# Reordering inside a six-stage transformer kernel: where the gate, the search totals and the attention projections stand in the instruction streams

### Which function is being tuned?

```python
x = x + 0.5 * L0_ffn(ln(x))    # 8 experts, sigmoid gates, top 2, exact gelu
x = x + L0_attn(ln(x))         # 16 heads of 8, causal
x = x + 0.5 * L0_ffn(ln(x))
x = x + 0.5 * L1_ffn(ln(x))    # "mix": 8 experts, softmax gate on a second layer norm
x = x + L1_attn(ln(x))         # 16 heads of 64, causal
x = x + 0.5 * L1_ffn(ln(x))

def L1_ffn(x):
    h = (x - mean) * rsqrt(var + 1e-5) * ln_gamma + ln_beta   # the gate's own norm
    probs = softmax(h @ Wr + br)
    # expert 0 has clean weights; experts 1 to 7 share one perturbed copy:
    # the top 5% of |w| suppressed, the bottom 5% amplified, by thresholds of sorted |w|
    pre = x @ W1s + b1s
    y = gelu(pre) @ W2s + b2s
    return sum_e probs[e] * y[e]
```

### What was edited?

In a mix stage the gate's transposes and logits move from between the first hidden units into unit 1 and unit 2 of the loop, on TensorE; ScalarE's parts follow two units later; the transposes of the gate weights and their product with the output biases stand one unit later. GpSimd's last weight split waits for the gate's norm. The first search's totals start at unit 4 instead of 5. In the first attention the six later projections stand four maxima apart, their subtraction two places behind, 17 maxima precede the first score instead of 15, ScalarE takes over the copy of V from VectorE, and the exponential's table is loaded at the stage's start.

```diff
@@ ffn_tensor
             hidden(0)
-            if gate:
-                gate[0]()
             hidden(1)
-            if gate:
-                gate[1]()
             for n in range(units):
...
                 if search is not None:
                     search(n, 1)
+                if gate and 0 < n <= len(gate):
+                    gate[n - 1]()
                 bias(n)
                 outputs(n)
@@ ffn_scalar
-                if n < len(gate):
-                    gate[n]()
+                if 2 <= n < 2 + len(gate):
+                    gate[n - 2]()
@@ bias_plan
-            return record(gates=(3,) * tk.chunks, keep=(5,) * tk.chunks, outer=(5,) * tk.chunks, add=(7,) * tk.chunks)
+            return record(gates=(4,) * tk.chunks, keep=(5,) * tk.chunks, outer=(6,) * tk.chunks, add=(7,) * tk.chunks)
@@ first attention
-        MAX_AHEAD, MAX_RATE = NF + 6, (NF + 1) / NF
+        MAX_AHEAD, MAX_RATE = NF + 8, (NF + 1) / NF
-        PROJECT = {at_: (1 + i_ // 2, i_ % 2) for i_, at_ in enumerate((0, 3, 6, 9, 13, 17))}
+        PROJECT = {at_: (1 + i_ // 2, i_ % 2) for i_, at_ in enumerate((0, 4, 8, 12, 16, 20))}
@@ attn0_tensor (also in the loop over scores)
-                if k - 1 in PROJECT:
-                    subtract(*PROJECT[k - 1])
+                if k - 2 in PROJECT:
+                    subtract(*PROJECT[k - 2])
@@ attn0_scalar
+            def keep_v():
+                act.wait_ge(n.v, 1)
+                act.wait_ge(const.vone, 2)
+                nc.scalar.activation(v0[:, :, :, 0:DH0],
+                                     psum[:, 4:6, :].rearrange("p b (t h c) -> p (b t) h c", t=TPC, h=H),
+                                     ACT.Copy).then_inc(n.vs, 1)
...
+            nc.scalar.activation(table[:, :], ident[:, 0:1], ACT.Exp)
             act.wait_ge(load.rows, 16)
             high(0, WQ)
             parts(0, WQ)
+            keep_v()
             for k in range(MAX_AHEAD):
                 if k in PROJECT:
                     high(*PROJECT[k])
-                    parts(*PROJECT[k])
-            nc.scalar.activation(table[:, :], ident[:, 0:1], ACT.Exp)
+                if k - 2 in PROJECT:
+                    parts(*PROJECT[k - 2])
             for v in range(ITEMS):
                 probs(v)
                 for k in max_items(v):
                     if k in PROJECT:
                         high(*PROJECT[k])
-                    if k - 1 in PROJECT and k - 1 >= MAX_AHEAD:
-                        parts(*PROJECT[k - 1])
+                    if k - 2 in PROJECT:
+                        parts(*PROJECT[k - 2])
@@ attn0_vector: keep_v taken out of first_keys
@@ search
-        FIRST_TOTAL = (5, 1)
+        FIRST_TOTAL = (4, 1)
@@ attn1_weights_gpsimd
                 pool.wait_ge(n.wload, 16 * (j + 1 + j // 3))
+                if j == 3:
+                    pool.wait_ge(*normed)
@@ gpsimd
-            attn1_weights_gpsimd(pool, tn1)
+            attn1_weights_gpsimd(pool, tn1, (mix[0].n2.u, mix[0].n2.u0 + T))
```

More of the change, by code:

```diff
@@ L1036, in attn0_vector @@
         def attn0_vector(dve, n):
[L1038 to L1043, removed]
             def first_keys():
@@ L1047, in first_keys @@
                 nc.vector.tensor_copy(tmp0[:, WK, :], slots[WK]).then_inc(n.hik, 1)
-                keep_v()
                 dve.wait_ge(n.sub, 2)
@@ L1450, in attn1_weights_sync, with attn1_weights_gpsimd @@
             sp.dma_start(A1.bv, a["bv"].partition_broadcast(P)).then_inc(load.a1, 16)
-        def attn1_weights_gpsimd(pool, n):
+        def attn1_weights_gpsimd(pool, n, normed):
             for j in range(4):
```

### Where does the old version spend its time?

How to read it: one execution, slowest core, us unless ns; L and a number is a source line. 1 busy time by engine, 2 the same in 40 slices (tenths; PEclk the granted TensorE clock), 3 DMA queues, 4 the chain that set the end, 5 groups by cost and what they waited for, 6 DMA issues and landing times.

```text
span 593.1 us, 10095 instructions; the slowest of 8 cores (581.1 to 593.1 us)
## 1 busy us (share of the span) xinstructions
PE 490.0 (83%) x3960; PEld 318.1 (54%) x3960; DVE 358.0 (60%) x979; ACT 298.5 (50%) x436; POOL 126.6 (21%) x177
## 2 busy tenths in 40 slices
PE   1999999966767877888869999999459976869857
PEld 0678777753222223232347787788237832546736
DVE  5736475665677688772285577531951468688562
ACT  1556456621366566667427656543134123747824
POOL 5211170000001222222100000039340043547300
PEclk9999999986897799997959999999658987879997
DMA  8622221100000000000000111000300004022000
GB/s 213 194 71 72 72 90 36 57 26 25 1 2 0 2 2 1 1 3 1 1 0 2 46 41 50 8 10 1 80 18 2 1 0 107 1 55 55 3 1 9
DMA packets 12225, 20.19 MB, mean 34 GB/s; under 512 B 3209, under 2 KB 5906, under 8 KB 12050
## 3 DMA queue, kind: packets, MB, share of 16 engines
q1 hardware_dynamic: 12178, 19.55, 11.5%
HBM read 12.04 MB, written 4.33 MB: 28 GB/s over the span
## 4 chain that ended last, share of the span: by engine, by line
PE 69%; DVE 17%; ACT 8%; issue 3%; DMA 2%; SPq 0%; ACTq 0%; DVEq 0%
PE psum L474 22%; PE psum L286 8%; PE psum L287 7%; PE psum L288 7%; PE psum L892 6%; ACT arena L993 3%; PE psum L847 2%; DVE mx L1819 2%; PE psum L872 2%; DVE mx L1064 2%; DVE bn L309 1%; PE psum L344 1%; DVE arena L329 1%; DVE x L543 1%; PE psum L878 1%
## 5 line engine op out<-in xcount | busy, mean ns | idle before, releaser
L474 PE MATMUL psum<-ws,arena 128*128 128x128 f32 x1024 | 128.1, 279 | 0.4 <-DVE x L543 0.2
L474 PEld LDWEIGHTS psum<-ws,arena 128*128 128x128 f32 x1024 | 123.1, 193 | 7.3 <-issue 2.2
L512 ACT ACTIVATE arena<-psum,b 128x1024 f32<-128x1024 f32 (+1 forms) x80 | 83.5, 1047 | 81.1 <-PE psum L288 81.0
L1064 DVE TENSOR_REDUCE mx<-psum 128x8 f32<-128x1024 f32 x72 | 85.9, 1220 | 27.8 <-PE psum L872 14.9
L993 ACT ACTIVATE arena<-psum 128x1024 f32<-128x1024 f32 x72 | 71.5, 1025 | 35.2 <-PE psum L847 34.7
L543 DVE SCALAR_TENSOR_TENSOR x<-psum,gw,x 128x128 f32<-128x128 f32 x144 | 39.1, 342 | 40.6 <-PE psum L474 39.9
L1033 POOL TENSOR_SCALAR_AFFINE_SELECT arena<-arena 128x256 f32<-128x256 f32 x64 | 26.1, 408 | 174.6 <-ACT arena L993 174.6
L286 PE MATMUL psum<-uH,ws 128*128 128x512 f16 x128 | 50.4, 394 | 0.0
L287 PE MATMUL psum<-uH,ws 128*128 128x512 f16 x128 | 50.1, 392 | 0.0
L288 PE MATMUL psum<-uL,ws 128*128 128x512 f16 x128 | 50.0, 391 | 0.0
L1200 DVE TENSOR_TENSOR below<-psum,rank 128x4 f32<-128x4 f32 x31 | 5.0, 162 | 62.6 <-PE psum L1266 61.7
(11 more groups left out here) (301 smaller groups left out, 970.5 us busy)
## 6 DMA issues: line engine op xcount, KB each, us to landing
kept<-ws SPq DMA_DIRECT2D x8, 512.0 KB, 4.1
ws<-kept SPq DMA_DIRECT2D x8, 512.0 KB, 3.7
arena<-arena SPq DMA_DIRECT2D x24, 128.0 KB, 2.4
arena<-in_W SPq DMA_DIRECT2D x8, 256.0 KB, 5.2
ws<-in_W SPq DMA_DIRECT2D x8, 256.0 KB, 4.6
arena<-in_PJ SPq DMA_DIRECT2D x2, 512.0 KB, 5.8
x<-in_x SPq DMA_DIRECT2D x1, 512.0 KB, 3.9
arena<-mrow SPq DMA_DIRECT2D x20, 2.0 KB
```

What stands on the lines that cost most here:

```text
L474: m = nc.tensor.matmul(b[:, t * D:(t + 1) * D], fh[:, n % HB, r], wo[:, w], start=q == 0 and t == 0, stop=q == FC - 1 and t == tk.per_chun ...
L512: nc.scalar.activation(dst, pre, func, bias=bias).then_inc(f.act, 1)
L1064: nc.vector.reduce_max(mx0[:, b % 2, :, at:at + 3 * step + 1:step], o_.rearrange("p (j s n) -> p j s n", j=2, n=P), AX_X).then_inc(n.mxd, 1)
```

### What were the times without the change?

| What | Value |
|---|---|
| Time, median of 3 runs | 590.13 us (588.03 to 627.7) |
| Profiled execution's own time; its span | 594.85 us; 593.1 us |
| Spans of the eight cores | 581.1 to 593.1 us |
| PE busy | 490.0 us (83%) |
| DVE busy | 358.0 us (60%) |
| ACT busy | 298.5 us (50%) |
| POOL busy | 126.6 us (21%) |
| Chain that ended last | PE 69%, DVE 17%, ACT 8%, issue 3%, DMA 2% |

### What happened to the run time?

Change in run time: -1.3%.

The changed kernel took 581.32 us (median of 4 runs, 579.67 to 585.28); the kernel before, 591.93 us (4 runs, 588.03 to 627.7, one of them disturbed and left out of the ratio). The ratio is 0.9869 with a 95% interval of 0.9829 to 0.991: faster by 1.3%, where 2.3% was forecast.

The account below looks back on a forecast made before the run. Where the change acts, TensorE was taken to idle at stage openings, waiting for VectorE, ScalarE or its own order. Terms of 8, 2, 2 and 2 us sum to 14: 590.1 to about 576.5 us, range 569 to 584.

Parts of the forecast that it names:

- First mix stage: First mix stage: GpSimd out of the second norm's stretch and useful matmuls ahead of the gate's transposes save 8 us.
- 4.9 plus 2 to 3: First mix stage: about 4.9 us from taking GpSimd out of the norm's stretch, some 2 to 3 from filling remaining idle time.
- Last mix stage: Last mix stage: same order without the GpSimd collision; 2 us, since ScalarE's table change still stalls later units.
- First attention: First attention: table load off the chain and projections every four maxima, less two more maxima before the first score; 2 us.
- Search: First expert stage: last total some 3 us sooner against TensorE's 3.07 us wait, but VectorE combines an expert there; 2 us.
- the likeliest case: Whole kernel: faster by over 2%, chance 0.58, against 0.40 for within 2% and 0.02 for slower by over 2%.

### Why was the prediction right on the mix stages and wrong on the attention?

The measured cause first: the 1.3% come from the mix stages. With both mix parts alone the kernel's ratio was 0.9851 (0.9783 to 0.9918); with everything but them, 0.9982 (0.9943 to 1.0021), no gain that can be told from none. Either part gives most of it: with GpSimd's wait alone the ratio was 0.9874 (0.9848 to 0.99), with the gate moved alone 0.990 (0.986 to 0.994). The largest single piece is a collision between GpSimd and VectorE in the first mix stage, 5.9 us.

- **First mix stage, forecast 8 us: right, 8.7 in the median of the cores (52.22 to 43.49).** GpSimd's cast and subtraction held up VectorE's second norm (7.62 us; 2.14 without them), and TensorE's gate transposes waited for it. Each of the two blocked one of the norm's eight scalings for its whole length, while an unblocked scaling takes 0.34 us. Core 6 of the kernel before:

```profile
431.54 0.34 DVE L329 TENSOR_SCALAR arena<-u,mv,nrm 128x128 f32<-128x128 f32 x1
432.28 1.89 POOL L1458 CAST arena<-arena 128x2048 f16<-128x2048 f32 x1 [7.31 <-DMA arena<-in_PJ]
432.30 1.94 DVE L329 TENSOR_SCALAR arena<-u,mv,nrm 128x128 f32<-128x128 f32 x1
434.17 4.22 DVE L329 TENSOR_SCALAR arena<-u,mv,nrm 128x128 f32<-128x128 f32 x1
434.25 4.06 POOL L1460 TENSOR_TENSOR arena<-arena 128x2048 f16<-128x2048 f32 x1
```

  Two cores of the kernel before, whose weights landed too late to collide, took 46.1 and 46.4 us for the stage, and with GpSimd's wait alone all eight came to 46.3. So the collision cost 5.9 us and the order of the gate, without a collision, 2.8. The prediction had read 4.9 from the norm's length: 0.6 of the difference is that it compared with the norm ahead (2.72 us) and not with the same norm unblocked (2.14). The rest lies behind the norm, where TensorE's granted clock stood at half until 19.3 to 20.1 us into the stage instead of 12.7 to 13.3; that the clock takes it is not shown by itself. The two parts are partly the same gain: with the gate moved alone the norm still took 7.75 us on a colliding core, and TensorE waited only 1.48. The prediction's sum kept them apart (4.9 plus 2 to 3), which came out well because the change made both. The Trainium skill (SBUF — State Buffer, section "SBUF: two separate sides") states that a GpSimd instruction and a VectorE instruction that takes the port pair they share hold it as an exclusive lock, so that the loser is blocked for a whole instruction. The traces agree: the two blocked scalings ended 0.08 us behind GpSimd's cast and its subtraction, and the eight took 2.14 us wherever GpSimd began after them.
- **Last mix stage, forecast 2 us: right, 1.7** (18.40 to 16.66).
- **First attention, forecast 2 us: wrong, 0.0** (164.15 to 164.18). The step that failed is that the opening's gain is the stage's gain: the prediction put nothing for what TensorE's clock does behind the opening. The opening did get shorter: the first exponential of a score starts 33.7 us into the stage instead of 37.7, and the first score matmul 32.6 instead of 35.2, although two more maxima precede it. But TensorE's granted clock then fell to half (1.2 of 2.4 GHz) at about 44 us and stayed there for 24 to 27 us on end on six of the eight cores, where the kernel before had two stretches, of at most 6.8 and 13.7 us. The exponentials of scores 15 to 30 took 26.7 us on core 0 instead of 22.9. On core 2 the same instructions met a half-clock stretch of 13.7 us; there they took 23.3 us and the stage 160.62. Windows over the whole stage, core 2 of the kernel before, then cores 2 and 0 of the changed kernel (start, end and length in us; busy time and number of instructions of PE, PEld, DVE, ACT, POOL; granted clock; DMA):

```profile
136.83:301.04 164.21, 126.17 (x1208) 46.70 (x1208) 107.12 (x141) 92.71 (x96) 26.01 (x64) 0.89 0.01 1
```

```profile
134.55:295.17 160.62, 125.54 (x1208) 47.16 (x1208) 105.74 (x140) 93.52 (x97) 26.13 (x64) 0.89 0.01 1
137.93:302.47 164.54, 130.82 (x1208) 48.08 (x1208) 105.71 (x141) 93.78 (x97) 26.02 (x64) 0.86 0.01 1
```

  At the same mean clock, 0.89, the stage is 3.6 us shorter with the new opening; at 0.86 nothing is left of it. Over all cores, TensorE stood at half clock for 34.0 to 43.0 us of this stage before (163.7 to 164.2 us on the three cores with up to 34.5), and for 43.8 to 45.1 after, core 2 with its 34.3 apart. In the kernel with the search and attention parts alone the new attention took 161.4 us on the one core with 38.5 us at half clock, and 163.3 to 164.5 on the seven with 43.8 to 45.0. On that core 23.9 of the 38.5 us were on end, so the whole time at half clock goes with the stage's time, and not the longest stretch alone. Inside the stage, the windows of the changed kernel, core 0 and then core 2, the same parts (44 to 58, 58 to 71, 71 to 90 us):

```profile
182.00:196.00 14.00, 11.76 (x75) 3.12 (x77) 9.70 (x11) 8.69 (x10) 2.85 (x7) 0.50 0.01 2
196.00:209.00 13.00, 12.35 (x92) 3.67 (x84) 7.02 (x6) 5.25 (x6) 2.03 (x5) 0.50 0.00 1
209.00:228.00 19.00, 14.97 (x167) 4.91 (x166) 15.28 (x16) 12.88 (x14) 4.47 (x11) 0.95 0.01 1
```

```profile
179.00:193.00 14.00, 12.44 (x79) 3.04 (x81) 9.61 (x10) 7.17 (x8) 2.86 (x7) 0.52 0.01 2
193.00:206.00 13.00, 10.35 (x135) 3.99 (x131) 10.44 (x11) 8.56 (x9) 2.86 (x7) 1.00 0.01 2
206.00:225.00 19.00, 15.38 (x175) 5.62 (x175) 15.34 (x17) 12.45 (x14) 4.49 (x11) 1.00 0.01 1
```

  In the middle window core 0 gets through 92 matmuls, core 2 through 135; VectorE and ScalarE, with 6 instructions each against 11 and 9, wait for TensorE. So neither the ring of PSUM slots nor VectorE holds the stage there. An attempt to shorten the stretch by making score matmuls twice did not move it reliably; in that run too the cores with the short stretch took 160.8 us and those with the long one 164.9 to 166.9. That the clock takes the time is shown by cores that run the same instructions; why the new opening brings more time at half clock on most cores is not, and no run took the edits of the attention apart.
- **Search, forecast 2 us: mis-sized, 0.5 in the median** (125.23 to 124.70). The last total comes 2.7 us sooner in the stage (114.0 instead of 116.8 in the median), as forecast, but TensorE's wait for it fell only from 3.07 to 1.78 us, and two units of outputs now stand behind the wait, not one. The way from the total ahead of it to this one takes 7.0 us in both kernels (121.01 to 128.03 on core 6 before, 121.17 to 128.20 on core 1 after); TensorE now has 5.1 us of matmuls to put into it instead of 3.8. The 32 matmuls behind the wait took 3.82 us on the four cores where the clock held and 5.45 on the four where it fell. Cores 1 and 0 of the changed kernel:

```profile
128.20 0.35 PE L1265 MATMUL psum<-cnt,ones 128*128 128x4 f32 x2 [1.78 <-ACT miss L1186]
128.42 3.82 PE L474 MATMUL psum<-ws,arena 128*128 128x128 f32 x32
```

```profile
126.57 0.35 PE L1265 MATMUL psum<-cnt,ones 128*128 128x4 f32 x2 [1.78 <-ACT miss L1186]
126.79 5.45 PE L474 MATMUL psum<-ws,arena 128*128 128x128 f32 x32
```

  In the kernel with the search and attention parts alone, five cores took 123.2 to 123.5 us in this stage (−1.8); the three whose granted clock fell to half right behind the wait took 125.3 to 126.7 (no gain, or a loss).
- **Given back elsewhere, not in the forecast:** 0.45 us in the second expert stage and 0.51 in the second attention. The latter goes with the gate's new place: 94.2 with that part alone, 93.4 with GpSimd's wait alone. No run took it apart further.

Forecast 14 us, found 9.4 in the median of the cores; the two terms that failed make 3.5 of the 4.6 between them. The forecast time of 576.5 was 4.8 us too low, and the likeliest case, faster by over 2%, did not come. (14 us off 590.1 are 576.1, so the forecast time is also 0.4 above its own sum.)

### What carries over to other kernels?

Look at all cores before pricing a wait: two that happened to miss a collision gave its price, 5.9 us, ahead of any run. Where an instruction takes several times its usual length, see what another engine does until it ends; here one wait moved 6 us of GpSimd's work (1.9 and 4.1) behind a norm and took 5.9 us off the stage. Do not book time taken out of a stretch ahead of one at half clock until the clock's row has been seen after: what made the attention 3.6 us shorter at an equal clock came to nothing in the median.

### What did the runs show of the hardware that was not expected?

TensorE's granted clock stayed at half for 27 us on end, though TensorE was listed as busy for 12.35 of 13 us in it; on another core it stood at full over the same instructions with 10.35 of 13 us listed busy. So the profile's busy time does not tell which of the two levels a stretch ran at. The Trainium skill (TensorE: Matmul & The Clock Gate, Part 1) states that the clock stands at 1.2 or 2.4 GHz by how busy the array has lately been, and the records of the eight cores show those two levels, 0.5 and 1.0, alone. And cores that run the same instructions part by their time at half clock: the new attention took 160.6, 161.4 and 163.3 to 164.5 us on cores with 34.3, 38.5 and 43.8 to 45.1 us of it.
